# The ends of two attentions, taken batch by batch

**Profiler page.** The page is one execution under the profiler, slowest core; times in us unless marked ns, Lnnn a source line. Parts: engine busy times, 40 slices in busy tenths (PEclk is TensorE's granted clock), DMA queues, the critical chain, the costliest instruction groups (busy, mean ns, idle before and its releaser), DMA issues.

```text
span 1978.5 us, 41068 instructions
## 1 busy us (share of the span) xinstructions
PE 1723.6 (87%) x16469; PEld 690.8 (35%) x16469; DVE 1630.6 (82%) x2423; ACT 1299.4 (66%) x2419; POOL 359.1 (18%) x511
## 2 busy tenths in 40 slices
PE   3699999999999956379967999999999999536998
PEld 2412222222222224258854122222222222335886
DVE  8899999999999758744459999999999996674443
ACT  3449999999999933012214699999999999201221
POOL 6200000000000003067622000000000000005773
PEclk9869999999999977579987799999999999757999
DMA  1224111011111123024422241111111111312443
GB/s 55 96 79 168 40 42 39 33 42 42 34 38 42 44 65 87 1 58 96 95 58 96 89 169 36 35 42 41 33 40 42 38 41 51 111 26 53 97 89 67
DMA packets 116254, 121.14 MB, mean 61 GB/s; under 512 B 21222, under 2 KB 77158, under 8 KB 116073
## 3 DMA queue, kind: packets, MB, share of 16 engines
q1 hardware_dynamic: 102760, 105.50, 16.9%
q0 software_dynamic: 13312, 13.12, 4.2%
HBM read 63.53 MB, written 45.88 MB: 55 GB/s over the span
## 4 chain that ended last, share of the span: by engine, by line
DVE 67%; PE 27%; issue 2%; POOL 2%; DMA 1%; ACT 1%; SPq 1%; DVEq 0%; POOLq 0%; ACTq 0%
DVE mx L1202 56%; PE ps L998 6%; PE ps L987 6%; PE ps L1012 4%; PE ps L805 2%; PE ps L918 2%; PE ps L789 1%; DVE bn L1064 1%; DVE hn L1100 1%; PE ps L795 1%; DVE r L1345 1%; PE ps L773 1%; PE ps L717 1%; PE ps L976 1%; PE ps L744 1%
## 5 line engine op out<-in xcount | busy, mean ns | idle before, releaser
L1202 DVE TENSOR_REDUCE mx<-ps 128x1 f32<-128x1024 f32 x1024 | 1165.7, 1213 | 6.5 <-PE ps L789 6.2
L658 ACT ACTIVATE r<-ps 128x512 f32<-128x512 f32 x2048 | 1098.5, 596 | 30.1 <-PE ps L795 15.6
L789 PE MATMUL ps<-kl,ql 48*128 48x512 bf16 x2048 | 640.3, 395 | 29.8 <-DVE ps L1197 13.0
L795 PE MATMUL ps<-ql,kl 51*128 51x512 bf16 x2048 | 638.6, 385 | 1.4 <-ACT r L658 1.3
L805 PE MATMUL ps<-r 128*16 128x256 f32 x8192 | 629.3, 385 | 0.0
L686 ACT ACTIVATE r<-ps 128x1024 f32<-128x1024 f32 x64 | 65.5, 1024 | 381.7 <-PE ps L987 381.7
L789 PEld LDWEIGHTS ps<-kl,ql 48*128 48x128 bf16 x2048 | 114.1, 94 | 471.5 <-DVE mx L1202 394.6
L805 PEld LDWEIGHTS ps<-r 128*16 128x16 f32 x8192 | 141.4, 94 | 391.3 <-ACT r L658 189.1
L385 POOL CAST mp<-mx 128x16 bf16<-128x16 f32 x64 | 12.7, 198 | 1107.7 <-ACT r L658 1026.8
L336 POOL DMA_INDIRECT r<-token_rows,r x128 | 125.5, 980 | 170.0 <-DVE r L1354 131.6
L795 PEld LDWEIGHTS ps<-ql,kl 51*128 51x128 bf16 x2048 | 127.3, 94 | 60.9 <-ACT r L658 59.6
(11 more groups left out here) (151 smaller groups left out, 1097.6 us busy)
## 6 DMA issues: line engine op xcount, KB each, us to landing
r<-in_w_dram SPq DMA_DIRECT2D x64, 256.0 KB
ql<-q_parts SPq DMA_DIRECT2D x128, 96.0 KB
kl<-k_parts SPq DMA_DIRECT2D x128, 96.0 KB
r<-r SPq DMA_DIRECT2D x64, 128.0 KB
contexts<-r SPq DMA_DIRECT2D x256, 32.0 KB
q_parts<-r SPq DMA_DIRECT2D x8, 768.0 KB, 3.5
k_parts<-r SPq DMA_DIRECT2D x8, 768.0 KB, 6.4
q_parts<-r SPq DMA_DIRECT2D x8, 512.0 KB, 4.5
```

The lines of the kernel that those rows point to most:

```text
L658: nc.scalar.activation(exps_of(kt, i)[:, h * HALF:(h + 1) * HALF], ring_bank(c), ACT.Exp).then_inc(S["c_free"], 1)
L789: return nc.tensor.matmul(bank(2 * (u % 2) + h), QL[rows_of, slot, qt * P:(qt + 1) * P], KL[rows_of, slot, h * HALF:(h + 1) * HALF], start ...
L795: nc.tensor.matmul(ring_bank(c), KL[rows_of, slot, kt * P:(kt + 1) * P], QL[rows_of, slot, h * HALF:(h + 1) * HALF], start=True, stop=True ...
L1202: nc.vector.tensor_reduce(mx[:, par, i * TB + qt:i * TB + qt + 1], bank(2 * (u % 2), 2), AX, ALU.max, negate=True).then_inc(S["a_free"], 1)
```

**Old kernel.**

- median of 3: 1980.37 us
- the profiled execution, its span: 1980.22 us, 1978.5 us
- granted clock of TensorE, mean: 0.916
- busy: TensorE, VectorE, ScalarE, GpSimd: 87%, 82%, 66%, 18%
- VectorE's maxima (line 1202), 1024 of them: 1165.7 us, 6.5 us idle before them
- VectorE's wait for inverse sums before line 1236: 41.7 us in 6 waits
- first attention: last product with v, last tile of the feed-forward added: 705.5 us, 768.2 us
- second attention: last product with v, last normalisation of the experts' stage: 1688.0 us, 1724.5 us

**Computes.**

```
x = x + 0.5 * ffn(layernorm(x))          # quantised 128x128 linear, blocks of 32
x = x + attn0(layernorm(x))              # 16 heads of 8
x = x + 0.5 * ffn(layernorm(x))
x = x + 0.5 * moe(layernorm(x))          # 8 experts, 256 tokens each per batch
x = x + attn1(layernorm(x))
x = x + 0.5 * moe(layernorm(x))

# an attention, per batch and head
s = q @ k.T / sqrt(8);  p = exp(s - max(s));  ctx = (p @ v) / sum(p)
attn = ctx.reshape(1024, 128) @ W_out + b_out
```

**Patch.** Loads of contexts and sums, inversions and inverse sums of batches 0 to 2 move from the end of the attention into pairs 10, 11, 12 and so on (p % 8 of 2, 3, 4). EARLY = 6 of the 8 projected groups belong to these batches. In the first attention they are projected inside units 10 to 15 of pair 30; in the second, after the last product with v. The last batch is inverted, multiplied, projected and added within the next stage, whose scales and normalisation are split into batches 0 to 2 and the last. In the feed-forward stage between them VectorE normalises all batches, in place of ScalarE for three.

```diff
 # sync engine, step of pair p
+                    if p % PP == 2 and p > PP:
+                        contexts_of(p // PP - 1)
+                    if p % PP == 3 and p > PP:
+                        inverses_out(p // PP - 1)
+                    if p % PP == 4 and p > PP:
+                        inverses_in(p // PP - 1)
...
                 for s in range(4):
                     step(last, s, has_load=s < 1, has_m=s < 3)
-                    if s < B - 1:
-                        contexts_of(s, PAIRS // 2 - 3)
-                for b in range(B - 1):
-                    inverses_of(b)
                 step(last + 1, 0, has_load=False, has_m=False)
-                contexts_of(B - 1, PAIRS // 2)
-                inverses_of(B - 1)
+                contexts_of(B - 1)
+                inverses_out(B - 1)
+                inverses_in(B - 1)
 # TensorE
+        EARLY = T // 4 - T // (4 * B)
+        PROJECT_AT = [(PAIRS - 2, u) for u in range(10, UNITS_A)]
...
+                        if n and c == 2:                      # feed-forward
+                            project(0, range(EARLY, T // 4))
...
+            def project(a, ys):
+                S = AT[a]
+                for y in ys:
+                    if y == AV_BANK:
+                        pe.wait_ge(S["u_evac"], PAIRS)
+                    if y == 0:
+                        pe.wait_ge(S["a_free"], UNITS_A * PAIRS)
+                    if 4 <= y < EARLY:
+                        pe.wait_ge(S["y_free"], y - 3)
+                    bias(projected(y), 1 + a)
+                    pe.wait_ge(S["norm"], y + 1)
+                    for i in range(4):
+                        last = nc.tensor.matmul(projected(y)[:, i * P:(i + 1) * P],
+                                                ctxT[:, y // 2, y % 2, i * P:(i + 1) * P], wo[a][:],
+                                                start=False, stop=i == 3)
+                    last.then_inc(S["y_full"], 1)
...
+                        if a == 0 and (p, u) in PROJECT_AT:   # unit u of pair p
+                            project(a, [PROJECT_AT.index((p, u))])
...
-                for y in range(T // 4):
...
+                if a:
+                    project(a, range(EARLY))
...
                 for g in range(T // 4):                        # experts
+                    if n and g == EARLY:
+                        project(1, range(EARLY, T // 4))
 # VectorE, feed-forward
-                means_and_scales(share=True)
+                means_and_scales((0, (B - n) * TB), share=n == 0)
                 for b in range(B + 1):
                     if b < B:
-                        normalised(b, 1)
+                        normalised(b, B if n else 1)
                         scales(b * TB, TB)
                     if b:
                         to_grid((b - 1) * TB, TB)
-                add_up(S, lambda y, xs: ...)
+                    if n and b == 1:
+                        invert(0, B - 1)
+                    if n and b == B - 2:
+                        last_batch(0)
+                        means_and_scales(((B - 1) * TB, T))
+                    if n and b == B - 1:
+                        add_up(S, join, end=T // 8)
+                add_up(S, join, first=n * T // 8)
...
+            def last_batch(a):
+                contexts(a, B - 1)
+                add_up(AT[a], join_of(a), first=EARLY)
 # VectorE, attention
                     p = 4 * it + s
+                    if p % PP == 3 and p > PP:
+                        invert(a, p // PP - 1)
...
                 for b in range(B - 1):
-                    invert(b)
-                for b in range(B - 1):
-                    contexts(b)
-                invert(B - 1)
-                add_up(S, join, end=T // 4 - 2)
-                contexts(B - 1)
-                add_up(S, join, first=T // 4 - 2)
+                    contexts(a, b)
+                add_up(S, join_of(a), end=EARLY)
 # VectorE, experts
-                means_and_scales()
+                means_and_scales((0, (B - n) * TB))
                 for t in range(0, T, 4):
+                    if n and t == (B - 1) * TB:
+                        invert(1, B - 1)
+                        last_batch(1)
+                        means_and_scales((t, T))
                     normalise(range(t, t + 4), X).then_inc(S["ready"], 1)
```

More of the change, by code:

```diff
@@ L69, in build @@
         R5 = sb("r5", [P, 8192])
+        rows = R2[0:3, 0:4 * D]
+        row_parts = R2[0:3, 4 * D:4 * D + 3 * D // 2].bitcast(bf16).rearrange("r (a d) -> r a d", a=3)
         QL = sb("ql", [P, SLOTS, N], bf16)
@@ L84, in build @@
         bqs = [sb(f"bqs{a}", [P, 1]) for a in range(2)]
-        rows = R2[0:3, 0:4 * D]
-        row_parts = R2[0:3, 4 * D:4 * D + 3 * D // 2].bitcast(bf16).rearrange("r (a d) -> r a d", a=3)
+        bv = sb("bv", [P, D])
         bias_of = sb("bias_of", [3, 3, D], bf16)
-        bv = sb("bv", [P, D])
         stat = sb("stat", [P, 8, T])
@@ L208, in blocks_of, with projected @@
                     each(amax), each(rsc), by_block(on_grid[:, t0 * D:(t0 + n) * D]))
+        EARLY = T // 4 - T // (4 * B)
+        PROJECT_AT = [(PAIRS - 2, u) for u in range(10, UNITS_A)]
+        def projected(y):
+            return bank(y % 4 if y < EARLY else y)
         RING = 2 * UNITS_A + 1
@@ L425, in maxima, with contexts_of, inverses_out, inverses_in @@
                                      mT[3 * TB * i:3 * TB * (i + 1), q % 2, :]).then_inc(S["m_in"][s], 16)
+                def contexts_of(b):
+                    sp.wait_ge(S["u_out"][0], 64 * (PP // 2) * (b + 1))
+                    sp.wait_ge(S["u_out"][1], 64 * (PP // 2) * (b + 1))
+                    if b:
+                        sp.wait_ge(S["sums_in"], 32 * b)
+                        sp.wait_ge(S["ctx_in"], 32 * b)
+                    for f in range(2):
+                        sp.dma_start(dense[HROW * f:HROW * (f + 1), b, :],
+                                     cd[1, f, b * P:(b + 1) * P, :].rearrange("(h o) (q t) -> h o q t", o=DH, q=4)[:, 0]
+                                     ).then_inc(S["sums_in"], 16)
+                    for f in range(2):
+                        sp.dma_start(ctxT[:, b, f, :], cd[0, f, b * P:(b + 1) * P, :]).then_inc(S["ctx_in"], 16)
+                def inverses_out(b):
+                    sp.wait_ge(S["inverted"], b + 1)
+                    sp.dma_start(zd[b].rearrange("f h (q t) -> (f h q) t", q=4), dense[:, b, :]).then_inc(S["sums_out"], 16)
+                def inverses_in(b):
+                    sp.wait_ge(S["sums_out"], 16 * (b + 1))
+                    if b:
+                        sp.wait_ge(S["inv_in"], 32 * b)
+                    for f in range(2):
+                        sp.dma_start(sumT[:, b, f, :], zd[b, f].rearrange("h (o t) -> h o t", o=1).broadcast_to([16, DH, HALF])
+                                     ).then_inc(S["inv_in"], 16)
                 def step(it, s, first=False, has_load=True, has_m=True, has_u=True):
@@ L479, in attention @@
                         step(it, s)
[L481 to L504, removed]
                 last = PAIRS // 4 - 1
@@ L582, in ffn @@
                 S = FQ[n]
-                normalise(range(1, B))
+                if n == 0:
+                    normalise(range(1, B))
                 for g in range(T // 4 + (n == 0)):
@@ L724, in ffn @@
                     pe.wait_ge(G["weights"], 16 * 7)
+                    pe.wait_ge(G["bias"], 4 + 16 * 3)
                 first = int(n == 0)
@@ L738, in ffn @@
                             pe.wait_ge(S["y_free"], y - 5)
+                        if n and y == 4:
+                            pe.wait_ge(AT[0]["y_free"], T // 4)
                         dst = bank(2 + y % 6)
-                        if n == 0 and y == 0:
-                            pe.wait_ge(G["bias"], 4 + 16 * 3)
                         bias(dst, 0)
@@ L754, in attention @@
                     elif g < T // 4:
-                        pe.wait_ge(G["shared"], B - 1 + a * (B - 1 + T // 8) + g - T // 8 + 1)
+                        pe.wait_ge(G["shared"], B - 1 + a * T // 8 + g - T // 8 + 1)
                     if g < T // 4:
@@ L1065, in tile_stats, with means_and_scales @@
                 return last
[L1067 to L1078, removed]
+            def means_and_scales(tiles=(0, T), share=False, twice=False):
+                at = slice(*tiles)
+                one, two = bn[:, at, 0:3], bn[:, at, 3:6]
+                nc.vector.tensor_tensor(stat[:, 0, at], one[:, :, 1], two[:, :, 1], ALU.add)
+                nc.vector.tensor_tensor(stat[:, 1, at], one[:, :, 1], two[:, :, 1], ALU.subtract)
+                link(nc.vector.tensor_tensor(stat[:, 4, at], one[:, :, 2], two[:, :, 2], ALU.add))
+                nc.vector.tensor_scalar(MEAN[:, at], stat[:, 0, at], 0.5, None, ALU.mult)
+                link(nc.vector.tensor_tensor(stat[:, 5, at], stat[:, 1, at], stat[:, 1, at], ALU.mult))
```

(52 more changed lines are left out.)

**Outcome.** Run time went up by 0.66%.

The changed kernel took 1994.01 us (median of 4, 1993.27 to 1994.46) against 1980.36 us for the kernel before: a ratio of 1.0066, 95% interval 1.0054 to 1.0078, so 13.65 us slower. The profiled execution of the change took 1994.29 us, its span 1992.6 us (before: 1978.5 us).

What follows compares the result with a forecast made beforehand. The prediction took VectorE to bound the kernel inside each attention, so work added there is paid in full. Its terms 6.4 - 2 + 5 = 9.4 us gave 1989.5 us, range 1981 to 1997 us.

Steps and rivals of the forecast that it cites:

- second attention's end: Last inversion behind 24 normalisations, its round trip bare at 7 to 8 us, 6.3 us saved behind: about 5 us later.
- VectorE's added work inside the attentions: Between score maxima, VectorE pays three inversions per attention in full: 3 x 1.18 + 3 x 0.95 = 6.4 us.
- first attention's end: Six projections delay last context some 8.4 us, three batches done meanwhile; following feed-forward stage ends 2 us earlier.
- strongest way to the other side: First attention: pairs absorb six projections, ScalarE's exponentials setting pace; end gains 16 us, about 1971 us; chance of faster 0.15.

**Why the prediction was right, and where its terms were off.**

The forecast was 1989.5 us; its own sum of 9.4 us, added to 1980.4 us, gives 1989.8. Measured were 1994.01 us, slower by 13.65 us, within the range of 1981 to 1997 us. In the traces the three terms of the sum come to 5.6 - 1.8 + 5.6 = 9.4 us as well. That they agree to the tenth is partly luck, since the last of them is made up otherwise than forecast; and 4.7 us fell where the sum had put nothing.

*The main cause* of the slower time is the place of the last batch's inversion at the second attention's end. The change puts it behind 24 normalisations of the next stage (inverse at 1714.6 us instead of 1695.9 us), so its trip through DRAM, 6.2 us from the end of the inverse to the contexts, no longer hides behind the additions. With that one inversion put ahead of the scales and nothing else altered, the kernel took 1982.25 us, 11.8 us less. Its trace places 7.8 us of these in this end (from the last product to the first count of the selection 42.3 us instead of 50.2, and 44.6 in the kernel before); most of the rest, 3.3 us, are two groups of products in the last stage that met the higher clock (1.96 instead of 3.75 us, 2.76 instead of 4.31 us), in code that the edit does not touch. The second of these groups was slow in the kernel before too (4.45 us), so the 1982.25 us are not proof that the rest of the change costs nothing. It is the main cause because undoing it gives most back: 7.8 us in the trace, against 4.0 to 5.3 us for cutting down the inversions inside the attentions. Measured against the kernel before, this end and VectorE's work inside the attentions cost the same, 5.6 us each.

*VectorE's added work inside the attentions, forecast at 6.4 us:* right in kind. Between its first and last maximum the first attention grew by 2.9 us, and the stretch up to the second's last maximum by 2.65 us, 5.6 us in all. With the six inversions cut to one column, which leaves those sums uninverted, 4.0 us came back between first and last maxima, of 5.0 us removed; between two kernels that both have the last inversion moved, it was 5.3 us. VectorE's idle time before its 1024 maxima had been 6.5 us in the whole kernel, so there was little to absorb them.

*The first attention's end, forecast 2 us shorter:* 1.8 us, by the sum that was made. The six projections delay the last product by 8.2 us (forecast 8.4), and the work done ahead on three batches gives 10.0 us back. The strongest way to the other side, that the pairs absorb the projections because ScalarE sets their pace, did not happen: both engines were full. From 695 to 700 us of the kernel before, TensorE was busy for 5.00 us and ScalarE for 4.97 us; in the same stretch of the changed kernel, while projections ran, TensorE stayed at 5.00 us and ScalarE fell to 2.47 us. Nor were the projections misplaced: put behind the last pair they made the kernel 11.1 us slower still (2005.15 us), since VectorE could then begin its additions only at 711.0 us instead of 685.8 us.

*The second attention's end, forecast 5 us longer:* 5.6 us, but made up otherwise. To the last normalisation it grew by 3.7 us: counted from the last product, the inverse came 12.3 us later (forecast 13), the contexts 10.3 us later (11.5), and 6.6 us were saved behind them (6.3). The other 1.9 us are a term that the forecast lacked: TensorE turned the last batch's tiles and scored at a granted clock of 0.66, after 6.55 us without work, with 3.29 us for 16 scoring products that took 1.90 us at 1.00 before. The split into batches makes that gap; before, TensorE turned tiles at the pace of 32 normalisations, and its clock had risen by the time it scored. In the changed kernel's first experts' stage, which is not split, the same 16 products still took 1.90 us at 1.00. The Trainium skill, "TensorE: Matmul & The Clock Gate", section "What's actually happening", says that the throttled state is the default and that activity releases it; the trace agrees, with 0.50 in the idle stretch ahead and 0.66 over the one after. Moving the inversion alone did not bring this back (3.57 us): a gap of 6.54 us is left there, and the clock falls from 1.00 to 0.50 in it. No run takes that gap away.

*The other 4.7 us were not in the forecast.* About 1.0 us fell in the first feed-forward stage, where a group of eight products that began at 38.4 us took 2.08 instead of 1.16 us. The changed code alone does not bring it: two of its variants with the same code there reached the first normalisation of the attention at 56.6 us, as the kernel before did, two others at 57.3 and 57.8 us, and the change at 57.8 us. Another 2.2 us fell in the last experts' stage, 1.8 us of them where the second unit's eight products took 3.75 us instead of 1.97; four of the five traces with the change show this, the one with the inversion moved alone does not. And 1.2 us, in the first selection search, are pieces in which the engine waited for nothing that the profile shows (5.42 us instead of 4.22); all five traces with the change have them (5.42 to 5.48 us), so they belong to it, and their cause is open. Of the first two groups, how much belongs to the change, through the moments at which its stages begin, is open as well. The same uncertainty lies on the medians with the inversions cut down (6.7 us less alone, 0.4 us less beside the moved inversion), so their price rests on the traces.

**What to carry to other kernels.**

Work that starts a round trip through memory belongs ahead of the independent work that can cover it, on the engine that does both in order: one inversion moved ahead of 24 normalisations gave back 7.8 us, more than any other single step that was measured here. Before a small operation is moved "earlier", look at who is bound there: 1 us of VectorE between two maxima cost nearly its full price, while behind the last maximum VectorE had waits of 3 to 14 us, for loads of sums and for inverse sums. And a stage split into batches saves waiting on one engine but may open gaps on another: count what TensorE's clock does behind each gap.

**What else the runs showed of the hardware.**

VectorE can be held up by GpSimd when both work on SBUF. In the changed kernel the two multiplications of the last contexts at the first end, 1.29 us for the pair in the kernel before, took 3.50 us while GpSimd multiplied; timeline of VectorE, and below it of GpSimd:

```profile
732.58 3.50 DVE L1217 TENSOR_TENSOR r<-r 128x512 f32<-128x512 f32 x2 [1.13 <-DMA r<-inverse_sums]
```

```profile
730.99 2.22 POOL L328 TENSOR_TENSOR t<-hn,rsc 128x1024 f32<-128x1024 f32 x1 [12.78 <-DVE amax L1151]
733.29 2.24 POOL L331 TENSOR_TENSOR hn<-r,amax 128x1024 f32<-128x1024 fp8e4 x1
```

The Trainium skill, "SBUF — State Buffer", section "Summary: rules for kernel authors", states that an operation of VectorE with two SBUF inputs and one of GpSimd that reads SBUF block each other, the second until the first is done; the trace agrees, the two multiplications ending at 733.76 and 736.08 us, each 0.55 us after an operation of GpSimd (733.21 and 735.53 us). Here it cost little, since TensorE was busy with the first projection and the bias of the second until about 736.4 us, and the second product began at 736.36 us.
